# Moving the transposed score parts from PSUM to SBUF on ScalarE instead of on VectorE

### What is the reference?

```python
xn = _rmsnorm(x, gamma)
q = (xn @ wq.T).reshape(B, N, 2, HEADS, DIM_KEY).transpose(2, 0, 1, 3, 4)   # 8 heads
sim = jnp.einsum('pbnhd,hkpd->pbnhk', q, keys)                              # 32 keys in each half
sx, ix = jax.lax.top_k(sim[0], TOPK)                                        # 16 of 32
sy, iy = jax.lax.top_k(sim[1], TOPK)
all_scores = (sx[..., :, None] + sy[..., None, :]).reshape(B, N, HEADS, TOPK * TOPK)
all_indices = (ix[..., :, None] * NUM_KEYS + iy[..., None, :]).reshape(B, N, HEADS, TOPK * TOPK)
scores, pk = jax.lax.top_k(all_scores, TOPK)
indices = jnp.take_along_axis(all_indices, pk, axis=-1)
h = jnp.einsum('bnd,bnhkd->bnhk', xn, table_down[indices])
h = jax.nn.gelu(h, approximate=False) * jax.nn.softmax(scores, axis=-1)
out = jnp.einsum('bnhk,bnhkd->bnd', h, table_up[indices])
# result: layernorm(x + out)
```

### What was edited?

parts_out is taken out of VectorE's program and put into ScalarE's, as an activation with the function Identity from the same bank into the same tile. Within a tile it stands behind turn 5 (first four heads) and behind turn 10 (last four) of ScalarE's 12 turns; on VectorE it stood between two steps of the search for the best pairs, and behind the sum of the weights. For the very first tile it is put between the hidden values of the first group. The hidden values of group 0 are therefore cut into two loops. Semaphores, banks and tiles are the same.

```diff
--- before.py
+++ after.py
@@ -930,14 +930,12 @@
                     f(rlen[k], rlen[k], ACT.Exp, scale=-0.5).then_inc(S["rlen_ok"], 1)
             fence(act, STAGES)
 
-            def hidden_values(grp):
-                act.preload_act_table_set("gelu_and_others")
-                with act.Fori(grp * CG, (grp + 1) * CG) as c:
+            def hidden_values(grp, pairs):
+                with act.Fori(grp * CG + 2 * pairs[0], grp * CG + 2 * pairs[1]) as c:
                     for n in range(EB):
                         act.wait_ge(S["hid_full"], c * EB + n + 1)
                         f(hidden[:, n, bass.ds((c - grp * CG) * CH, CH)],
                           ps[:, HB[grp][n % len(HB[grp])], :], ACT.Gelu).then_inc(S["hid_done"], 1)
-                act.preload_act_table_set("natural_log_exp_and_others")
 
 
             def scores_out(t, q):
@@ -946,6 +944,13 @@
                 need(act, S["split_ok"], t - 1)
                 need(act, S["bias_ok"], t - 1)
                 f(sim[q].rearrange("p h s k -> p (h s k)"), ps[:, 7, :], ACT.Identity).then_inc(S["sim_evac"], 1)
+
+            def parts_out(t, q, part):
+                act.wait_ge(S["sp_turned"], 2 * t + part + 1)
+                need(act, S["a_fill"], 2 * NA * (t - 1))
+                need(act, S["d_fill"], 2 * ND * (t - 1))
+                f(splitT[q][:, 4 * part:4 * part + 4, :].rearrange("p h t -> p (h t)"),
+                  ps[:, 3, :], ACT.Identity).then_inc(S["sp_evac"], 1)
 
             def a_cut(t, q, n):
 
@@ -991,6 +996,8 @@
                         a_weight(t - 1, 1 - q, 2 * NA - 1)
                     if n == 4 and comes(t + 2):
                         scores_out(t + 2, q)
+                    if n in (5, 10) and comes(t + 1):
+                        parts_out(t + 1, 1 - q, n // 10)
                     if n == 8 and not first:
                         out_copy(t - 1)
                     if n == 8 and comes(t + 1):
@@ -1007,7 +1014,15 @@
                     scores_out(1, 1)
                 else:
                     act.wait_ge(S["ct_used"], 2 * t0)
-                hidden_values(grp)
+                act.preload_act_table_set("gelu_and_others")
+                if grp:
+                    hidden_values(grp, (0, CG // 2))
+                else:
+                    hidden_values(grp, (0, 1))
+                    parts_out(0, 0, 0)
+                    hidden_values(grp, (1, CG // 2))
+                    parts_out(0, 0, 1)
+                act.preload_act_table_set("natural_log_exp_and_others")
                 if not grp:
                     gap_exp(0)
                     log_sum(0)
@@ -1283,13 +1298,6 @@
                 v.scalar_tensor_tensor(out=nbias[q], in0=lnz, scalar=-1.0, in1=smax, op0=ALU.mult,
                                        op1=ALU.subtract).then_inc(S["bias_ok"], 1)
 
-            def parts_out(t, q, part):
-                dve.wait_ge(S["sp_turned"], 2 * t + part + 1)
-                need(dve, S["a_fill"], 2 * NA * (t - 1))
-                need(dve, S["d_fill"], 2 * ND * (t - 1))
-                v.tensor_copy(splitT[q][:, 4 * part:4 * part + 4, :].rearrange("p h t -> p (h t)"),
-                              ps[:, 3, :]).then_inc(S["sp_evac"], 1)
-
             def d_cut(t, q, k):
                 h = D_HEADS[k % ND]
                 dve.wait_ge(S["d_fill"], t * (2 * ND) + k + 1)
@@ -1336,7 +1344,6 @@
                 d_cut(t, q, 1)
                 if more:
                     pairs8(nxt, r)
-                    parts_out(nxt, r, 0)
                     pairs_drop8(nxt, r)
                 d_cut(t, q, 2)
                 if more:
@@ -1348,7 +1355,6 @@
                 d_cut(t, q, 3)
                 if more:
                     weight_sum(nxt, r)
-                    parts_out(nxt, r, 1)
                 if not first:
                     moments(t - 1)
                 if more:
@@ -1375,10 +1381,8 @@
                         stage(0, 0)
                     for part in range(2):
                         best8(1, 1, part)
-                    parts_out(0, 0, 0)
                     weight_sum(0, 0)
                     biases(0, 0)
-                    parts_out(0, 0, 1)
                 tile(t0, 0, True, t0)
                 at += step.n
                 step.turn(0, at, 0)
```

### What did one profiled run look like?

The page is one execution under the profiler, slowest core; times in us unless marked ns, Lnnn a source line. Parts: engine busy times, 40 slices in busy tenths (PEclk is TensorE's granted clock), DMA queues, the critical chain, the costliest instruction groups (busy, mean ns, idle before and its releaser), DMA issues.

```text
span 899.7 us, 19525 instructions
## 1 busy us (share of the span) xinstructions
PE 823.3 (92%) x4403; PEld 590.5 (66%) x4467; DVE 709.7 (79%) x4193; ACT 707.7 (79%) x1239; POOL 379.7 (42%) x475
## 2 busy tenths in 40 slices
PE   5896889999749899999999999998999999999997
PEld 4332556656318577777777777676877777777776
DVE  3365666852165699999999999916999999999982
ACT  3785453545678899899889988879989988998886
POOL 0100014323023465565556555633555655555552
PEclk9998999999999899999999999999999999999999
DMA  7000000000000000000000000000000000000000
GB/s 208 1 0 0 0 1 0 0 1 0 0 0 2 0 4 5 3 3 6 3 3 3 6 3 4 7 5 0 5 5 3 6 3 3 3 6 3 3 7 7
DMA packets 13978, 7.25 MB, mean 8 GB/s; under 512 B 1372, under 2 KB 13808, under 8 KB 13936
## 3 DMA queue, kind: packets, MB, share of 16 engines
q1 hardware_dynamic: 13936, 6.78, 2.8%
HBM read 4.68 MB, written 2.10 MB: 8 GB/s over the span
## 4 chain that ended last, share of the span: by engine, by line
DVE 49%; PE 24%; issue 16%; ACT 6%; DVEq 2%; DMA 1%; SPq 1%; POOL 0%; ACTq 0%; POOLq 0%
DVE arena L1229 9%; PE ps L502 7%; DVE arena L1256 5%; DVE arena L1234 5%; DVE arena L1224 5%; DVE arena L1297 4%; DVE arena L1252 3%; PE ps L646 3%; DVE arena L1263 3%; DVE arena L1243 3%; PE ps L670 2%; PE ps L505 2%; PE ps L671 2%; PE ps L672 2%; DVE att_lo L1290 1%
## 5 line engine op out<-in xcount | busy, mean ns | idle before, releaser
L505 PE MATMUL ps<-ident,arena 128*128 128x128 f32 x1933 | 294.3, 275 | 9.3 <-DMA arena<-in_x 9.0
L955 ACT ACTIVATE arena<-ps,arena 128x512 bf16<-128x512 f32 x384 | 268.5, 700 | 19.9 <-PE ps L693 19.8
L505 PEld LDWEIGHTS ps<-ident,arena 128*128 128x128 f32 x1933 | 242.5, 142 | 57.5 <-issue 15.1
L962 ACT ACTIVATE arena<-ps,arena 128x512 f32<-128x512 f32 x384 | 270.6, 705 | 0.4 <-PE ps L699 0.3
L693 PE MATMUL ps<-sel,att_lo 128*128 128x512 f32 x384 | 199.1, 519 | 6.9 <-DVE att_lo L1290 3.4
L445 POOL TENSOR_TENSOR arena<-arena 128x512 f32<-128x512 f32 x64 | 82.0, 1281 | 206.5 <-DVE arena L1297 206.5
L436 POOL TENSOR_TENSOR arena<-arena 128x512 f32<-128x512 f32 x128 | 131.6, 1050 | 24.6 <-PE ps L505 20.3
L699 PE MATMUL ps<-arena,neg_ident 128*128 128x512 bf16 x320 | 122.2, 382 | 0.0
L1297 DVE SCALAR_TENSOR_TENSOR arena<-ps,arena 128x512 f32<-128x512 f32 x128 | 94.8, 740 | 28.2 <-PE ps L502 28.2
L693 PEld LDWEIGHTS ps<-sel,att_lo 128*128 128x128 f32 x384 | 73.2, 191 | 51.2 <-ACT arena L962 35.2
L1229 DVE MATCH_REPLACE8 arena<-arena 128x32 f32<-128x32 f32 x512 | 82.7, 172 | 0.0
(11 more groups left out here) (186 smaller groups left out, 1441.4 us busy)
## 6 DMA issues: line engine op xcount, KB each, us to landing
arena<-in_x SPq DMA_DIRECT2D x4, 512.0 KB, 6.2
out<-arena SPq DMA_DIRECT2D x32, 64.0 KB, 1.5
arena<-in_table_down SPq DMA_DIRECT2D x1, 512.0 KB
arena<-in_ffn_wq SPq DMA_DIRECT2D x1, 512.0 KB, 7.2
w<-in_W SPq DMA_DIRECT2D x2, 256.0 KB, 5.4
up<-in_table_up SPq DMA_DIRECT2D x1, 512.0 KB, 6.0
wsq<-in_squares SPq DMA_DIRECT2D x1, 320.0 KB
arena<-in_keys SPq DMA_DIRECT2D x2, 64.0 KB
```

The source lines that it names most:

```text
L505: return mm(dst, src, idn, is_transpose=True, start=start, stop=stop, skip_group_check=True)
L955: f(pen[n % 2], ps[:, n % RING, :], ACT.Relu, bias=cutb[q][:, h:h + 1], scale=-BIG).then_inc(S["a_pen"], 1)
L962: f(mexp[n % 2], ps[:, n % RING, :], ACT.Exp, bias=nbias[q][:, h:h + 1]).then_inc(S["a_exp"], 1)
```

### What were the times without the change?

| | |
|---|---|
| median of 3 runs | 900.52 us (899.59 to 901.85) |
| profiled execution, span | 899.7 us |
| PE busy | 823.3 us (92%) |
| VectorE (DVE) busy | 709.7 us (79%) |
| ScalarE (ACT) busy | 707.7 us (79%) |
| GpSimd (POOL) busy | 379.7 us (42%) |
| chain that ended last | DVE 49%, PE 24%, issue 16%, ACT 6% |

### What did the forecast say?

VectorE was taken as the bound at 17.8 us a tile, then ScalarE at 17.2 busy plus 0.2 waiting, 17.4. The 0.4 us saved over 32 tiles is 13 us: 900.5 - 13 = 887.5 us, range 875 to 901.

### What happened to the run time?

The edit saved 1.6% of the run time.

The kernel takes 886.89 us in the median (885.23 to 888.0) against 900.97 us before: a ratio of 0.984, 95% interval 0.9823 to 0.9857. The profiled execution has a span of 884.3 us against 899.7.

A forecast was written before the change was run, and what follows sets the result against it.

The forecast's parts named there:

- VectorE set the pace before: In the 32 tiles of the span's last two thirds, VectorE is the bound: busy 39.80 of 40 us, 17.8 us a tile.
- VectorE sheds 1.1 us a tile with the casts and goes to 16.6 us: In every tile, two casts of 674 ns leave VectorE; about 1.1 us counts, leaving it near 16.6 us.
- ScalarE is busy 17.2 us a tile afterwards: In every tile, two moves of 588 ns add 1.18 us to ScalarE's 16.0 us of busy time, making 17.2.
- 0.2 us of waiting remain on ScalarE: Of ScalarE's 1.86 us of waits a tile, 0.2 us remains, so a tile takes 17.4 us.
- The wait for the output shrinks because VectorE's third cut no longer stands behind a cast: ScalarE's wait before copying the output, 10.9 us in nine tiles, takes the first move and also shrinks; no size given.
- 0.4 us in each of 32 tiles: Each of the 32 tiles gains 0.4 us, 13 us in all; nothing outside the tiles changes by over a microsecond.
- ScalarE is the new limit: In the tiles after the change, ScalarE at 17.2 us busy sets the pace, above VectorE's 16.6 us.
- The rival forecast: ScalarE's waits in the tiles don't shrink: 18.4 us a tile, about 920 us; half kept, near 903; slower given 0.09.

### Why the time was forecast rightly, and what the forecast had missed

The change made the kernel 1.6% faster (900.97 to 886.89 us, a tile from 17.84 to 17.24 us) for two reasons that act on the same engine. VectorE, full before with 39.8 of 40 us, loses two casts a tile; and, as the exponential that releases GpSimd's products now stands behind ScalarE's second move, VectorE's last operation of a tile ends before the products start and takes 347 instead of 1048 ns. Each was shown alone. In the kernel before, with both casts left on VectorE and only the release of the products put 0.6 us later, the time fell to 889.2 us. In the kernel after, with only that release put earlier again, the operation took 966 ns and the kernel 893.4 us. So the avoided collision is worth 11.7 us with the casts on VectorE. Without them it is worth up to 6.5 us: that run also reordered ScalarE's steps a little, and VectorE's addition of 8 elements grew from 582 to 884 ns in it. The casts are worth 7.5 us with the collision (900.9 to 893.4 us) and 2.3 us without it (889.2 to 886.9 us). The two reasons don't add up, since with both gone the tile stands at the next bound, ScalarE with TensorE. The 7.5 us may be too low: with only the first cast moved and the collision in place the kernel took 891.6 us, less than the 893.4 with both moved and the collision, and the small addition took 454 ns there.

Point by point:

- **VectorE set the pace before: right.** Letting one operation of VectorE run undisturbed, with the same instructions on every engine, gave 11.7 us. With ScalarE making the moves but VectorE given other work in the casts' places the kernel took 933 us.
- **VectorE sheds 1.1 us a tile with the casts and goes to 16.6 us: the step that was incomplete.** VectorE's busy time fell from 39.80 / 40 x 17.84 = 17.75 to 37.67 / 40 x 17.24 = 16.24 us, by 1.5 us. Of this 0.70 us is the last operation (1048 - 347 ns), which the prediction didn't name; an addition of 8 elements grew by 0.1 us. That leaves about 0.9 us for the two casts by subtraction, where 1.1 was counted. But this doesn't show that 1.1 was too much: in the timeline before the change the next instruction starts 0.60 us behind a cast's start (454.17 and 454.77 us), 1.2 us for two, and other instructions changed a little too (the 16 match-and-replace of a tile from 170 to 176 ns). The row that told of the collision was there before the change: a 128x128 operation at 1048 ns in the median whose shortest run took 343 ns.
- **ScalarE is busy 17.2 us a tile afterwards: too high.** Measured 38.37 / 40 x 17.24 = 16.54 us, 0.5 us more than before and not 1.18. The move itself takes 600 ns, but neighbouring activations overlap: after the second move the next penalty starts 0.48 us behind its start (timeline: 451.26 and 451.74 us), and busy time counts an overlap once. How much of the rest lies in waits that earlier hid under a neighbour's tail can't be split from these rows.
- **0.2 us of waiting remain on ScalarE: too low.** It waits 4.8 us for the output and 1.7 us before penalties in 160 / 17.24 = 9.3 tiles, 0.70 us a tile. The two errors nearly cancel: 16.54 + 0.70 = 17.24 us, where 17.2 + 0.2 = 17.4 was forecast.
- **The wait for the output shrinks because VectorE's third cut no longer stands behind a cast: it shrank, the reason isn't shown.** It went from 10.9 to 4.8 us in nine tiles. But with moves of 64 columns, and so no cast ahead of that cut either, it was 7.8 us, as it was with only the first move on ScalarE. It was 4.8 us in each kernel with both full moves on ScalarE and nothing added on VectorE, the one with the collision brought back included. So it goes with how much of the tile ScalarE itself fills.
- **0.4 us in each of 32 tiles: both factors were off, and the product fitted by luck.** A tile in the steady stretches gained 0.58 us (eleven tiles took 195.98 us before and 189.69 after; eleven of the second group 196.21, from 661.74 to 857.95 us, and 189.67, from 653.38 to 843.05 us). These 22 tiles gave 12.8 of the 15.4 us between the two profiled spans (899.7 and 884.3 us); the ten at the starts and ends of the groups and all that lies ahead of the tiles gave only 2.6. At 0.58 us in all 32 tiles the gain would have been 18.6 us. At the starts and ends of the groups the kernel before often had no collision to lose: in 7 of its 32 tiles the last operation took 0.34 to 0.35 us already.
- **ScalarE is the new limit: likely in substance, and not read from the chain.** The chain of waits of the kernel after gives PE 79%, and TensorE waits for the second move in each tile. But when the second move stood one turn earlier, this wait was gone, TensorE waited as long for ScalarE in other places, and the time was the same, 886.86 us. What is left idle on ScalarE is 0.70 us of waits for TensorE, so it is ScalarE together with its exchange with TensorE. That TensorE's own matmuls set the 17.24 us was tested by no run. Against it speaks that in the kernel before with the products later, TensorE did two tiles in a row in 34.19 us (scores at 643.31 and 677.50 us), 17.1 each, with the same matmuls; but it was busy for 34.05 of them, so it can't be far behind. ScalarE's load was to be separated from the exchange by moves of 64 columns instead of 512; that kernel took 893.7 us, as the shorter move let the collision come back. How far a smaller load of ScalarE alone would go is left open.
- **The rival forecast, that ScalarE's waits don't shrink (903 to 920 us), did not come about:** they went from 1.86 to 0.70 us a tile. Its lower end, 903 us, doesn't follow from its own terms either: of the waits it let 1.86 - 0.59 = 1.27 us remain, and with half of that a tile takes 16.0 + 1.18 + 0.64 = 17.8 us, as before, and the kernel about 901 us.

How the collision works is what the Trainium skill, "SBUF — State Buffer", section "Who interferes with whom", states: VectorE's second pair of SBUF ports is GpSimd's only one, an operation such as tensor_scalar from SBUF to SBUF can take both pairs when its operands meet some conditions, "Whoever issues first gets the shared pair for the whole instruction", and the other blocks until it ends. The traces agree: the operation takes 1048 ns where a product of GpSimd began 0.08 us ahead of it, and 347 ns where none runs; the casts, with their only input in PSUM, took 660 to 692 ns in all tiles of the kernel before. In each of the three kernels looked at, the slowed operation ends about 0.1 us behind the first product (which takes about 1.03 us): at 440.48 us before, at 455.32 with moves of 64 columns, at 456.40 in the kernel after with the products earlier. One point the recorded starts don't bear out: with moves of 64 columns the operation is recorded as starting 0.03 us ahead of the product and was still the one that waited. That it is this lock and no other meeting of the two engines is the skill's account; the runs show the meeting and its cost.

### What carries over to other kernels?

Before pricing a move of work between engines, look for instructions whose median is far above their minimum: 343 ns at best and 1048 ns in the median was a loss of 0.7 us a tile on the engine that set the pace, as much as one of the moved casts, and to be had without moving any work. Multiply a gain a tile only by the tiles that can have it: those at the starts and ends of the groups had little of it here. Moving work shifts when other engines are released; ask which pair of VectorE and GpSimd operations on SBUF will meet or part by it. And a wait in the chain may not be what sets the time: put its cause earlier at equal load before believing it.

### What did the runs show of the hardware?

- Order decides by tenths of a microsecond: products that began 0.08 us before VectorE's 128x128 operation made it 1048 ns, products 0.77 us behind its start left it at 347 ns. With moves of 64 columns they began 0.03 us after its recorded start, and it still took 1159 ns.
- The loss isn't only on VectorE's side. With an added 128x512 operation of two SBUF inputs on VectorE, GpSimd's cast of the same size took 1080 instead of 610 ns, and its sum of two heads 1560 instead of 1280 ns. The Trainium skill, "SBUF — State Buffer", section "Who interferes with whom", says that a VectorE instruction with two SBUF inputs contends with a GpSimd instruction that reads SBUF. The trace agrees: VectorE's addition of 8 elements a partition takes 167 ns at best and up to 922 ns in the kernel after; in the kernel before such a one ran from 454.97 to 455.45 us and ended with the GpSimd sum that had begun at 454.15 us (1.27 us).
- Activations of ScalarE follow each other faster than they take: recorded durations of 0.69 to 0.76 us, starts 0.57 us apart where nothing is waited for (the kernel before, about 440 us).
